# Second attention: another order of query blocks, scores spread out, some products issued twice

**Trace summary.** How to read it: one execution, slowest core, us unless ns; L and a number is a source line. 1 busy time by engine, 2 the same in 40 slices (tenths; PEclk the granted TensorE clock), 3 DMA queues, 4 the chain that set the end, 5 groups by cost and what they waited for, 6 DMA issues and landing times. The chain is left out here.

```text
span 2822.7 us, 57360 instructions
## 1 busy us (share of the span) xinstructions
PE 2579.4 (91%) x20200; PEld 1649.8 (58%) x20200; DVE 2019.1 (72%) x3770; ACT 1555.6 (55%) x2791; POOL 1077.7 (38%) x1013
## 2 busy tenths in 40 slices
PE   6899999999999999999949999778988898899999
PEld 6577677776777777677735556642222223466665
DVE  5767787677786867777766998547777774775544
ACT  3466666666675666666735666323556466543322
POOL 1345545455554545545626887310010002420000
PEclk7999999999999999999968999876889799999999
DMA  3000000000000000000000000020000000332211
GB/s 105 10 2 7 12 7 11 8 1 12 7 11 8 11 3 7 12 7 11 2 28 21 16 24 1 20 105 1 2 23 24 1 1 24 118 117 68 64 64 50
DMA packets 33472, 72.29 MB, mean 26 GB/s; under 512 B 7257, under 2 KB 11481, under 8 KB 33177
## 3 DMA queue, kind: packets, MB, share of 16 engines
q1 hardware_dynamic: 31960, 67.66, 7.3%
q0 software_dynamic: 1216, 0.79, 0.1%
HBM read 61.55 MB, written 6.68 MB: 24 GB/s over the span
## 5 line engine op out<-in xcount | busy, mean ns | idle before, releaser
L539 POOL TENSOR_TENSOR a_p_lo<-a_p,a_p_hi 128x512 f16<-128x512 f32 (+3 forms) x640 | 650.2, 1023 | 657.7 <-ACT a_p_hi L693 654.6
L768 DVE TENSOR_TENSOR a_s<-a_ps_s,a_neg_rows 128x512 f32<-128x512 f32 (+3 forms) x640 | 386.8, 605 | 150.1 <-PE a_ps_s L613 100.4
L692 ACT ACTIVATE a_p<-a_s 128x512 f32<-128x512 f32 (+3 forms) x640 | 359.9, 562 | 210.1 <-DVE a_s L768 209.3
L1669 DVE TENSOR_REDUCE a_partial<-a_ps_m 128x1 f32<-128x512 f32 (+3 forms) x640 | 349.0, 604 | 103.2 <-PE a_ps_m L1593 61.9
L626 PE MATMUL a_ps_z<-a_v_hi,a_p_hi 128*128 128x129 f16 x2176 | 398.6, 221 | 3.4 <-DVE a_zn L778 3.4
L628 PE MATMUL a_ps_z<-a_v_hi,a_p_lo 128*128 128x129 f16 x2176 | 397.3, 220 | 0.0
L627 PE MATMUL a_ps_z<-a_v_lo,a_p_hi 128*128 128x128 f16 x2176 | 396.7, 219 | 0.0
L1650 ACT ACTIVATE a_p<-a_ps_s 128x1024 f32<-128x1024 f32 (+3 forms) x320 | 268.1, 894 | 222.7 <-PE a_ps_s L1620 221.7
L742 DVE TENSOR_REDUCE a_partial<-a_ps_aux 128x1 f32<-128x512 f32 (+3 forms) x640 | 361.0, 601 | 0.0
L693 ACT ACTIVATE a_p_hi<-a_s 128x512 f16<-128x512 f32 (+3 forms) x640 | 354.0, 553 | 0.0
L626 PEld LDWEIGHTS a_ps_z<-a_v_hi,a_p_hi 128*128 128x128 f16 x2176 | 212.5, 98 | 52.7 <-issue 17.5
(11 more groups left out here) (354 smaller groups left out, 6046.6 us busy)
## 6 DMA issues: line engine op xcount, KB each, us to landing
w_stage<-in_f_chunks SPq DMA_DIRECT2D x25, 384.0 KB, 3.3
f_cw<-cw SPq DMA_DIRECT2D x32, 256.0 KB, 3.2
wa_stage_odd<-in_w_odd SPq DMA_DIRECT2D x10, 640.0 KB, 3.9
w_stage<-in_f_experts SPq DMA_DIRECT2D x8, 512.0 KB, 3.6
f_cw<-cw SPq DMA_DIRECT2D x16, 224.0 KB, 3.0
wa_stage_even<-in_w_even SPq DMA_DIRECT2D x9, 384.0 KB, 3.0
set_wmod<-in_wmod SPq DMA_DIRECT2D x2, 1536.0 KB, 9.1
f_cw<-cw SPq DMA_DIRECT2D x16, 192.0 KB, 2.8
```

Source lines behind the costliest of these rows:

```text
L539: nc.gpsimd.tensor_tensor(p_lo[:, u % PR, c:QB], p32[:, u % EB, c:QB], p_hi[:, u % PR, c:QB], ALU.subtract).then_inc(p_lo_ready, 1)
L692: nc.scalar.activation(p32[:, u % EB, c:QB], s32[:, u % SR, c:QB], ACT.Exp, scale=scale)
L768: nc.vector.tensor_tensor(s32[:, u % SR, c:QB], ps_s[:, u % SB, c:QB], neg_rows[:, h % 2, qb * QB + c:(qb + 1) * QB], ALU.add).then_inc(s_ ...
L1669: nc.vector.tensor_reduce(partial[:, h % 2, h // 2, qt % TPB, kb:kb + 1], ps_m[:, place[step] % AB, 0:max_keys1(qt, kb)], AX_X, ALU.max).t ...
```

**Old kernel.**

| | before |
|---|---|
| median of 3 runs | 2826.88 us |
| profiled execution: its own time, its span | 2824.43 us, 2822.7 us |
| TensorE busy | 2579.4 us (91%) |
| VectorE busy | 2019.1 us (72%) |
| ScalarE busy | 1555.6 us (55%) |
| granted TensorE clock, mean | 0.935 |

**Computes.**

```python
q = (x @ Wq).reshape(b, s, H, HD).transpose(0, 2, 1, 3)      # s = 2048, H = 16, HD = 16
...
scores = jnp.einsum('bhqd,bhkd->bhqk', q, k)
causal = jnp.tril(jnp.ones((s, s), dtype=bool))
scores = jnp.where(causal, scores, -jnp.inf)
attn = jax.nn.softmax(scores * scale, axis=-1)
ctx = jnp.einsum('bhqk,bhkd->bqhd', attn, v).reshape(b, s, D)
return ctx @ Wo + bo
```

**Patch.** The groups' blocks now run 0 1 2 3, 3 2 1 0, 0 1 2 3, 3 2 1 0; before, only the last group ran from long to short. In the estimate, a maximum's fixed part goes from 120 to 70 elements, and the exponential's from 200 elements at 1200 to 100 at 1150 per us. The scores of a block are placed evenly over the time until the next block's maxima are ready, if that is longer than the exponentials need. A product of the maxima is called lonely if, by the estimate, TensorE streams for less than 0.7 of the 3.4 us around it; such a product is issued twice, into the same bank, with the same result.

```diff
-BLOCKS1 = [(g, qb) for g in range(FOURS) for qb in (range(NB) if g < FOURS - 1 else reversed(range(NB)))]
+BLOCKS1 = [(g, qb) for g in range(FOURS) for qb in (range(NB) if g % 2 == 0 else reversed(range(NB)))]
...
-            vector += (max_keys1(*item[3:]) + 120) / 960
+            vector += (max_keys1(*item[3:]) + 70) / 960
...
-    for s, (n, g, qb, kt) in enumerate(STEPS1):
+
+    def natural(s):
+        return 2 * (2 * (QB - first_col(*STEPS1[s][2:])) + 100) / 1150
+
+    for n in range(len(BLOCKS1)):
+        steps = [s for s, step in enumerate(STEPS1) if step[0] == n]
         scalar = max(scalar, ready[n])
-        place.append(scalar)
-        timed.append((scalar, ("S", s)))
-        scalar += 2 * (2 * (QB - first_col(qb, kt)) + 200) / 1200
+        spread = (ready[n + 1] - scalar) / sum(map(natural, steps)) if n + 1 < len(BLOCKS1) else 1.0
+        for s in steps:
+            place.append(scalar)
+            timed.append((scalar, ("S", s)))
+            scalar += max(1.0, spread) * natural(s)
...
-    return [item for _, item in sorted(timed, key=lambda x: x[0])]
+    timed.sort(key=lambda x: x[0])
+    return [item for _, item in timed], lonely_maxima1(timed)
+
+
+def lonely_maxima1(timed):
+    window, least, clock = 3.4, 0.7, 2400.0
+
+    def streams(item):
+        if item[0] == "MAX":
+            return max_keys1(*item[3:]) / clock
+        if item[0] in ("S", "PV"):
+            return (2 if item[0] == "S" else 4) * (QB - first_col(*STEPS1[item[1]][2:])) / clock
+        return 0.0
+
+    lonely = set()
+    for at, item in timed:
+        if item[0] == "MAX" and sum(streams(other) for t, other in timed if abs(t - at) < window / 2) < least * window:
+            lonely.add(item)
+    return lonely
...
+                    if step in lonely:
+                        nc.tensor.matmul(bank[:, 0:keys], q_stack[r, g % 2, pair, qt * P:(qt + 1) * P],
+                                         k_stack[r, g % 2, pair, kb * QB:kb * QB + keys], start=True, stop=True)
                     last = nc.tensor.matmul(bank[:, 0:keys], q_stack[r, g % 2, pair, qt * P:(qt + 1) * P],
                                             k_stack[r, g % 2, pair, kb * QB:kb * QB + keys], start=True, stop=not diagonal)
```

More of the change, by code:

```diff
@@ L1509, in attention1_order @@
                 timed.append((at + 0.02, ("LOAD", n // NB + 2)))
-    return [item for _, item in sorted(timed, key=lambda x: x[0])]
+    timed.sort(key=lambda x: x[0])
[13 more added lines that the diff above has]
+    return lonely
 def attention1_block(nc, stacks, v_all, halves, context, ident):
-    order = attention1_order()
+    order, lonely = attention1_order()
     place, _ = number_steps(order, {"MAX": "AUX", "MROW": "AUX", "ZTURN": "AUX"})
```

**Outcome.** Slower: a run takes 1.1% more time than it did.

The changed kernel takes 2857.12 us (median of 4 runs, 2853.78 to 2859.05) against 2825.92 us beside it: 31 us slower, ratio 1.0111 (95% interval 1.0093 to 1.0128). The profiled execution took 2853.78 us, its span is 2852.0 us.

The account below looks back on a forecast made before the run. TensorE and its varying clock bound the second attention; at most about 60 us from a clock never lowered, against some 40 us of repeated products, partly in gaps, net 27 us: 2800 us, range 2772 to 2830.

Parts of the forecast that it names:

- The sum: Second attention: 606 us of VectorE and ScalarE work at 60 us per 40 us takes about 404 us, against some 470.
- TensorE is the limit, and its clock is worth time: Second attention: TensorE, busy about nine tenths in every stretch, bounds the stage; its granted clock varies from 0.54 to 1.00.
- the clock rises: Second attention: the granted clock comes near 0.92, not 1.00; a never lowered clock would give at most about 60 us.
- the price of the repeats: Second attention's maxima: a third of 640 products run twice at about 0.2 us each, some 40 us of TensorE.
- the way to the other side: Repeats in second attention's maxima don't hold the clock; 200 cost some 80 us less spreading's gain; about 2850 us; slower 0.16.
- every stretch of low clock is a loss: Second attention: low-clock stretches do 40.3 to 49.6 us of VectorE and ScalarE work per 40 us; 60 was taken as reachable.
- scores laid evenly hold the clock up as dense ones do: Second attention: scores and value products spread evenly between the next block's maxima help keep the clock near 0.92; no separate size.

**Why the prediction was wrong.**

**What was forecast.** 27 us faster, to 2800 us: TensorE sets the pace of the second attention, and evenly spread scores and repeated products would raise its clock. The sum took 60 us of VectorE's and ScalarE's work in 40 us, as in the stretches of full clock, as the pace of the whole stage, which gives up to about 60 us, and set some 40 us of repeated products against it, part of them in gaps. Measured: 31 us slower. (470 us less 404 are 66 us and not 60, and the 338.1 us are 615 of the 640 maxima; all take 349.0. Neither slip decides anything.)

**Main cause.** TensorE does set the pace, and the change adds to its time: it was busy 26.3 us longer in a stage that took 28.5 us longer. It does so in two ways. First, the spreading takes the clock away in the maxima of the longest blocks, where TensorE has most to do. Without the repeats, and with all else of the change, the kernel took 2848 us, 22 us more than before; the longest blocks' maxima took 212.2 us in all against 187.8, and all other blocks' 281.6 against 283.9. With the scores put back to the front as well, the longest blocks' maxima took 194.0 us; in the two of them that gained most, the clock was 0.71 and 0.79 where the spread scores had it at 0.61 and 0.69. Added alone to the kernel with the new estimates, the spreading cost 29 us (2859 against 2830 us): the clock over the stage fell from 0.81 to 0.77, and the same 1280 value products took 182.8 us instead of 164.6. Second, the repeats bring the clock back, from 0.79 to 0.86 over the stage, but they take 111.0 us of TensorE's busy time themselves: the longest blocks gained 9.5 us by them, the others lost 16, and the kernel took 9 us more (2857 against 2848).

**The shares depend on the order in which the parts are added.** Estimates, order of blocks, spreading, repeats: the medians go 2830, 2845, 2848, 2857 us, and the spreading seems to cost 3 us. With the spreading ahead of the order of blocks they go 2830, 2859, 2848, 2857 us, and it costs 29. One reason for this is a wait of 10 to 12 us that the new order of blocks brings and the spreading removes; it is told below.

**Right: TensorE is the limit, and its clock is worth time.** In the third group's longest block the changed kernel and the one with repeats in two blocks alone ran the very same list: at a clock of 0.96 the block took 46.9 us, at 0.79 it took 53.3. The Trainium skill, page "TensorE: Matmul & The Clock Gate", Part 1, says that the clock knows two levels, 1.2 and 2.4 GHz. By that, a figure between 0.50 and 1.00 is a mean over time spent at each of them. The slices that stand at 0.50 and at 1.00 agree.

**Right in direction, too high in size, wrong in effect: the clock rises.** I forecast about 0.92. Over the stage it came to 0.86 from 0.82, and the stage took 500.2 us instead of 471.7. The rise came from the repeats: without them it was 0.79. A higher clock was taken for a gain; here more work was paid for it than it gave back.

**Failed: the price of the repeats.** I put a third of 640 at 0.2 us, 40 us. 301 stood twice, at 0.37 us of busy time each (111.0 / 301), and both the count and the price were too low. The price is that of a clock that rises, and many stood where it did not: in the first group's block 1, where all products stood twice, it was 0.50. In its block 2 TensorE was busy 43.66 of 45.50 us by the records, repeats and all, and the clock was 0.53; before, that block took 37.3 us at 0.68. With the repeats alone put into the kernel before, 312 of them took 134.3 us of TensorE, the kernel took 26 us longer, and the clock of the stage fell to 0.77. Busy time is not time lost, though: 111.0 us of it cost 9 us in the whole change, 134.3 us of it 26, and with the scores put back to the front 246 repeats cost 26 us as well (2871 against 2845 us).

**Near by luck: the way to the other side.** It said that the repeats would not hold the clock up and would cost some 80 us, less what the spreading gives, and named 2850 us; the spreading would have to give some 57 us for that. In the change the repeats did raise the clock, from 0.79 to 0.86, and cost 9 us, and no run shows the spreading to give more than 14. Two errors of opposite sign bring 2850 near 2857.

**Failed: that every stretch of low clock is a loss.** The sum took 60 us of work in 40 us as reachable everywhere, though it was read from stretches where ScalarE had work as well. In the third group's longest block of the kernel before, the clock is lowest at the end of the maxima, where no scores are left:

```profile
2203.80:2211.40 7.60, 6.74 (x57) 1.98 (x57) 6.75 (x13) 5.92 (x7) 0.00 (x0) 1.00 0.00 0
2211.40:2218.90 7.50, 6.96 (x54) 1.63 (x54) 5.84 (x11) 5.93 (x7) 0.63 (x1) 1.00 0.01 2
...
2226.40:2233.90 7.50, 7.29 (x22) 1.92 (x21) 7.46 (x14) 0.00 (x0) 0.00 (x0) 0.50 0.00 0
```

(The columns: stretch, length, products, weight loads, VectorE, ScalarE, GpSimd, clock, DMA.) The last runs at half the clock and VectorE is busy 7.46 of 7.50 us: for these maxima alone the lower clock is enough. Adding up two engines' work made such a slice look half idle (7.46 us, against 12.67 in the first of these rows), though the engine that was needed never stood still. VectorE waited in mixed stretches, and the spreading, added alone, made more of them, at a lower clock.

**Failed: that scores laid evenly hold the clock up as dense ones do.** Alone it cost the 29 us named above. The spreading did what was hoped where it had enough to lay out (here without repeats, new order of blocks): with the longest block's scores beside block 2's maxima, that stretch of the second group ran at 1.00 in 34.3 us, against 36.3 us at 0.81 with the scores up front and all else equal. With fewer scores beside more maxima, it thinned the dense stretch out: in the third group's longest block 46.5 us at 0.79 became 53.3 us at 0.69.

**Not seen: the order of blocks and the DMA queue.** The forecast gave the order of blocks no price. Alone it cost 17 us. With the scores up front, loads for the last group then go out ahead of a row of maxima, and TensorE waits 10.3 us for that row with the new order and estimates (the block took 53.2 us), 12.2 us with the new order alone and 12.4 us in the change without its spreading. The spreading moves those scores and loads later, and the wait is gone, so the parts don't add: with new order and new estimates the spreading makes no clear difference (2848 against 2845 us), and undone in the whole change it made the kernel 14 us slower (2871 us). That was not what I expected of that run.

**Open.** That a higher clock makes the same list faster is shown. Why the clock falls in one mixed stretch and not in another is not: the same list with the same repeats ran at 0.79 in one kernel and at 0.96 in another, so shares of a few us by block are not firm. For the 14 us that the spreading gives beside the repeats I have no proof beyond the block with that wait, which there took 53.5 us against the changed kernel's 40.3; the repeated products differ between these two kernels too, 246 against 301. No run moved the loads of the last group alone, so that they cause the wait is read from the order in time.

**What to carry to other kernels.**

A low clock costs only where TensorE is waited for: before filling a thin stretch, look whether the engine behind it stands still there. Dummy products take TensorE's time whether the clock rises or not, so count them and price them from rows at the lower clock. Test each part of such a change alone and in place: here the order of blocks, the spreading (with the new estimates) and the repeats each lost 17 to 33 us alone, the new estimates alone changed nothing clear, and together they lost 31. When an order of work is changed, look also at which loads now go out ahead of a small transfer that an engine waits for.

**What the runs showed of the hardware.**

By the records TensorE was busy 19.09 of 19.70 us in the first group's block 1 of the changed kernel, with every product of its maxima issued twice, and the granted clock was 0.50 throughout. A busy TensorE in the records does not say that it runs fast: in the block 2 that took 45.5 us it was busy 96%, at a clock of 0.53, and VectorE was idle for 17.5 us. The Trainium skill, page "Trainium Kernel Development and Optimization", section Performance Expectations, calls matmul busy time a bad metric for how close a kernel is to the roofline, because matmuls are pipelined. The trace agrees that it is a bad one, but on account of the clock (96% busy at 0.53); no run here shows what part pipelining has in it.

A block's clock is not settled by its own instructions: with the same list and the same repeats the third group's longest block ran at 0.79 and took 53.3 us in one kernel, and at 0.96 and 46.9 us in another.

A row of maxima (four transfers of 1 KB) issued behind sixteen loads of 64 or 128 KB on SyncE's DMA queue kept TensorE waiting for 10.3 us, where the waits for all rows of the stage come to 1.7 us when the loads go out later.
